# Attention start and tail: first rotary tables spread by TensorE from eight rows, last scores over seven PSUM banks, last sums inverted through TensorE

## What was changed

Start: of the first half of cos and sin only the eight different rows are loaded, on ACT's queue. DVE builds an 8 x 128 matrix of ones and zeros from the identity, PE spreads the rows over 128 partitions with two float32 matmuls ahead of the projections, and ACT copies them from PSUM. On SP's queue the query weights and the second half of x follow the first half of x directly; the second halves of the tables are loaded as before.

Tail: from score 216 (of 256) on, when the maxima are done, scores go round over the seven banks of max_ps and score_ps, four in a row, and each block of four applies runs in whole columns (512) behind them, where it ran in two halves of 256.

Last unit: the sums are brought to token order by four matmuls with `of_sum` (one column a head), DVE inverts them from PSUM, 16 matmuls with a broadcast column as weights and the identity as data spread them over the rows, and DVE multiplies from PSUM. The gather, the two transfers and POOL's product of this unit are gone.

```diff
+    ALONE = (UNITS - 1) * STEPS - 8
...
+        spread = sb("a_spread", [HD, P])
+        table_rows = [wqkv[0:HD, table, 0:N] for table in range(2)]
...
         def score_bank(what, n):
+            if what == "score" and n >= ALONE:
+                return (n - ALONE) % (MAX_BANKS + BANKS)
             return score_ring.index((what, n)) % BANKS
+
+        def scores_of(n):
+
+            bank = score_bank("score", n)
+            if n < ALONE:
+                return score_ps[:, bank]
+            return max_ps[:, bank] if bank < MAX_BANKS else score_ps[:, bank - MAX_BANKS]
...
         @block.sync
         def _(sp):
             sp.dma_start(w[:, 2:4], io["w0"][:, 2:4]).then_inc(weights_loaded[KEY], 16)
-            for k in range(2):
-                sp.dma_start(xt[:, k], io["xT"][:, k * N:(k + 1) * N]).then_inc(x_loaded[k], 16)
-                if k:
-                    sp.dma_start(w[:, 0:2], io["w0"][:, 0:2]).then_inc(weights_loaded[QUERY], 16)
-                sp.dma_start(cos[:, k * N:(k + 1) * N], io["cos0"][:, k * N:(k + 1) * N]).then_inc(cos_loaded[k], 16)
-                sp.dma_start(sin[:, k * N:(k + 1) * N], io["sin0"][:, k * N:(k + 1) * N]).then_inc(sin_loaded[k], 16)
+            sp.dma_start(xt[:, 0], io["xT"][:, 0:N]).then_inc(x_loaded[0], 16)
+            sp.dma_start(w[:, 0:2], io["w0"][:, 0:2]).then_inc(weights_loaded[QUERY], 16)
+            sp.dma_start(xt[:, 1], io["xT"][:, N:2 * N]).then_inc(x_loaded[1], 16)
+            sp.dma_start(cos[:, N:2 * N], io["cos0"][:, N:2 * N]).then_inc(cos_loaded, 16)
+            sp.dma_start(sin[:, N:2 * N], io["sin0"][:, N:2 * N]).then_inc(sin_loaded, 16)
...
-            gather_sums(UNITS - 1)
-            spread_inverses(UNITS - 1)
...
-            divide(UNITS - 1)
...
             act.dma_start(identf[:], io["ident"]).then_inc(ident_loaded, 16)
+            for table, rows in enumerate((io["cos0"], io["sin0"])):
+                act.dma_start(table_rows[table], rows[::HEADS, 0:N]).then_inc(rows_loaded, 16)
             act.dma_start(bias[:], io["bias0"]).then_inc(bias_loaded, 16)
...
+            def read_table(table):
+                act.wait_ge(tables_spread, table + 1)
+                nc.scalar.activation((cos, sin)[table][:, 0:N], score_ps[:, table], ACT.Copy).then_inc(tables_ready, 1)
...
+            for table in range(2):
+                read_table(table)
             take_high(0)
...
-                        nc.scalar.activation(probs[:, n % PROBS], score_ps[:, score_bank("score", n)], ACT.Exp,
+                        nc.scalar.activation(probs[:, n % PROBS], scores_of(n), ACT.Exp,
...
+            nc.vector.tensor_copy(spread[:].rearrange("k (d g) -> k d g", g=HEADS),
+                                  identf[0:HD, 0:HD].unsqueeze(2).broadcast_to([HD, HD, HEADS])).then_inc(spread_ready, 1)
...
                 dve.wait_ge(projected, i + 1)
-                dve.wait_ge(cos_loaded[k], 16)
+                if k:
+                    dve.wait_ge(cos_loaded, 16)
+                else:
+                    dve.wait_ge(tables_ready, 2)
                 nc.vector.scalar_tensor_tensor(out=cos_part[:, i % 2], in0=plain, scalar=bias[:, 2 * z:2 * z + 1],
                                                in1=cos[:, at], op0=ALU.add, op1=ALU.mult)
-                dve.wait_ge(sin_loaded[k], 16)
+                if k:
+                    dve.wait_ge(sin_loaded, 16)
...
-            for u in range(UNITS - 2, UNITS):
-                invert(u)
+            invert(UNITS - 2)
+            last = UNITS - 1
+            dve.wait_ge(sums_flipped, 1)
+            nc.vector.reciprocal(inverted[:, last % 2], max_ps[:, 0, 0:N * GH // P]).then_inc(inverted_ready, 1)
+            dve.wait_ge(inverses_spread, 1)
+            nc.vector.tensor_tensor(attended[:, last], outs[:, last % 2], max_ps[:, 1], ALU.mult).then_inc(attended_ready, 1)
...
+                if what == "score" and n >= ALONE:
+                    ring = MAX_BANKS + BANKS
+                    if n == ALONE:
+                        pe.wait_ge(max_read, SCORES // 2)
+                        pe.wait_ge(shift_copied, UNITS)
+                    if n >= ALONE + MAX_BANKS:
+                        pe.wait_ge(probs_ready, n - ring + 1 if n >= ALONE + ring else ALONE)
+                    return
...
-                if kb == 0 and part == 1:
+                alone = u * STEPS + kb * GH >= ALONE
+                if part == 1 and (kb == 0 or alone):
                     return
...
-                columns = slice(part * N // 2, (part + 1) * N // 2) if kb else slice(0, N)
+                columns = slice(part * N // 2, (part + 1) * N // 2) if kb and not alone else slice(0, N)
                 for at, h in enumerate(SCORE_HEADS):
                     n = u * STEPS + kb * GH + at
                     done = nc.tensor.matmul(out_ps[32 * h:32 * h + VW, columns], v[:, kb, unit_at(u)[0] * GH + h], probs[:, n % PROBS, columns],
-                                            start=(kb == 0), stop=(kb == CPB - 1 and part == 1))
-                    if part == 1 or kb == 0:
+                                            start=(kb == 0), stop=(kb == CPB - 1 and (part == 1 or alone)))
+                    if part == 1 or kb == 0 or alone:
                         done.then_inc(probs_used, 1)
+
+            def flip_last_sums():
+
+                pe.wait_ge(consts_loaded, (len(later) + 1) * 16)
+                pe.wait_ge(out_read, UNITS)
+                pe.wait_ge(max_read, SCORES // 2)
+                for qb in range(UQ):
+                    done = nc.tensor.matmul(max_ps[:, 0, qb * GH:(qb + 1) * GH], outs[:, (UNITS - 1) % 2, qb * P:(qb + 1) * P], held["of_sum"][:],
+                                            start=True, stop=True)
+                done.then_inc(sums_flipped, 1)
+
+            def spread_last_inverses():
+
+                pe.wait_ge(inverted_ready, UNITS)
+                for qb in range(UQ):
+                    for h in range(GH):
+                        of_head = inverted[:, (UNITS - 1) % 2, qb * GH + h:qb * GH + h + 1].broadcast_to([P, P // GH])
+                        done = nc.tensor.matmul(max_ps[32 * h:32 * h + 32, 1, qb * P:(qb + 1) * P], of_head, identf[:], start=True, stop=True)
+                done.then_inc(inverses_spread, 1)
...
             pe.wait_ge(warm_set, 1)
             for bank in range(2):
                 keep_warm(bank)
+            pe.wait_ge(spread_ready, 1)
+            pe.wait_ge(rows_loaded, 2 * 16)
+            for table in range(2):
+                nc.tensor.matmul(score_ps[:, table], spread[:], table_rows[table], start=True, stop=True).then_inc(tables_spread, 1)
             for i in range(len(SIDES)):
                 project(i)
...
-                        nc.tensor.matmul(score_ps[:, score_bank("score", n)], k_[rows_of(h), pair_of(j, h), kb * P:(kb + 1) * P],
+                        nc.tensor.matmul(scores_of(n), k_[rows_of(h), pair_of(j, h), kb * P:(kb + 1) * P],
                                          q[rows_of(h), pair_of(j, h), half * N:(half + 1) * N], start=True, stop=True).then_inc(scored, 1)
                         if at % 2 == 0:
                             beside(n + LEAD)
-                        elif kb > 0:
-                            apply(u, kb - 1, at // 2)
-                        elif u > 0:
-                            apply(u - 1, CPB - 1, at // 2)
+                        before = (u, kb - 1) if kb > 0 else (u - 1, CPB - 1)
+                        if at % 2 and n >= GH:
+                            if before[0] * STEPS + before[1] * GH < ALONE:
+                                apply(*before, at // 2)
+                            elif at == GH - 1:
+                                apply(*before, 0)
             for part in range(2):
                 apply(UNITS - 1, CPB - 1, part)
+            flip_last_sums()
+            spread_last_inverses()
```

More of the change, by code:

```diff
@@ L127, in attend @@
         outs, inverses = sb("b_outs", [P, 2, N]), xt
+        spread = sb("a_spread", [HD, P])
+        table_rows = [wqkv[0:HD, table, 0:N] for table in range(2)]
         x_loaded = [sem(f"a_x_loaded{k}") for k in range(2)]
-        cos_loaded, sin_loaded = [sem(f"a_cos_loaded{k}") for k in range(2)], [sem(f"a_sin_loaded{k}") for k in range(2)]
+        cos_loaded, sin_loaded, rows_loaded = sem("a_cos_loaded"), sem("a_sin_loaded"), sem("a_rows_loaded")
+        spread_ready, tables_spread, tables_ready = sem("a_spread_ready"), sem("a_tables_spread"), sem("a_tables_ready")
         weights_loaded = [sem(f"a_weights_loaded{z}") for z in range(2)]
@@ L150, in attend @@
         scored, probs_ready, probs_used = sem("b_scored"), sem("b_probs_ready"), sem("b_probs_used")
-        out_read = sem("b_out_read")
+        out_read, sums_flipped, inverses_spread = sem("b_out_read"), sem("b_sums_flipped"), sem("b_inverses_spread")
         attended_ready = sem("b_attended_ready")
@@ L164, in tile_at @@
             return u, i // GH // 2, i // GH % 2, i % GH
```

(2 more changed lines are left out.)

## What the kernel has to compute

```python
def _L0_attn_ref(x, wq, bq, wk, bk, wv, bv, wo, bo):
    h = NUM_HEADS            # 16
    hd = d // h              # 8
    q = x @ wq.T + bq
    k = x @ wk.T + bk
    v = x @ wv.T + bv
    ...
    cos = jnp.repeat(jnp.cos(freqs), 2, axis=-1)[None, None]
    sin = jnp.repeat(jnp.sin(freqs), 2, axis=-1)[None, None]
    q = q * cos + rotate_half(q) * sin
    k = k * cos + rotate_half(k) * sin
    scores = jnp.einsum('bhqd,bhkd->bhqk', q, k) / jnp.sqrt(jnp.float32(hd))
    attn = jax.nn.softmax(scores, axis=-1)
    out = jnp.einsum('bhqk,bhkd->bhqd', attn, v)
    out = out.transpose(0, 2, 1, 3).reshape(b, s, d)
    return out @ wo.T + bo
...
x = _layernorm(x + _L0_attn_ref(...), axis=-1)
x = _layernorm(x + _L0_ffn_ref(...), axis=-1)
x = _layernorm(x + _L1_attn_ref(...), axis=-1)
x = _layernorm(x + _L1_ffn_ref(...), axis=-1)
```

## Where the time went without the edit

| | us |
|---|---|
| time, median of 3 runs | 423.05 (422.81 to 423.20) |
| the profiled execution's own time | 423.27 |
| its span, slowest core (core 6) | 421.5 |
| spans of the other cores | 414.5 to 420.7 |
| PE / DVE / ACT / POOL busy | 362.1 / 258.9 / 250.4 / 77.4 |
| granted TensorE clock, mean of core 6 | 0.918 |

### One profiled run, no edit

One profiled execution on the slowest core, in us unless ns is written; L12 is line 12 of the kernel. 1 busy time (PEld: TensorE's weight loads), 2 busy tenths in 40 slices (PEclk: granted clock), 3 DMA queues, 4 the chain that ended last, 5 costly groups with the idle time before them and its releaser, 6 DMA issues. The chain is left out here.

```text
span 421.5 us, 6824 instructions; the slowest of 8 cores (414.5 to 421.5 us)
## 1 busy us (share of the span) xinstructions
PE 362.1 (86%) x2590; PEld 211.6 (50%) x2590; DVE 258.9 (61%) x458; ACT 250.4 (59%) x477; POOL 77.4 (18%) x97
## 2 busy tenths in 40 slices
PE   5888799999999999999971895889999999957771
PEld 1344333333333333333321764579999999956341
DVE  2598989899999999990000434444434645792336
ACT  1299188888888888889860242434454357612432
POOL 5311100010103070101012213422233241412000
PEclk9899889999999999999995999689999999985855
DMA  7100292000000000000000000000000000000000
GB/s 163 48 0 0 51 308 64 11 20 11 20 13 18 12 18 16 15 12 18 18 12 27 0 0 0 2 0 2 2 0 2 0 2 2 0 2 0 1 0 25
DMA packets 10704, 9.65 MB, mean 23 GB/s; under 512 B 4944, under 2 KB 7664, under 8 KB 10544
## 3 DMA queue, kind: packets, MB, share of 16 engines
q1 hardware_dynamic: 10384, 9.16, 7.7%
q10 hardware_dynamic: 288, 0.07, 0.1%
HBM read 8.70 MB, written 0.33 MB: 21 GB/s over the span
## 5 line engine op out<-in xcount | busy, mean ns | idle before, releaser
L412 DVE TENSOR_REDUCE b_half_max<-b_max_ps 128x2 f32<-128x1024 f32 x128 | 151.1, 1216 | 12.5 <-PE b_max_ps L468 12.3
L359 ACT ACTIVATE b_early<-b_score_ps 128x512 f32<-128x512 f32 x256 | 138.3, 598 | 27.1 <-PE b_score_ps L548 18.1
L548 PE MATMUL b_score_ps<-b_q,b_k 64*128 64x512 f32 x256 | 93.2, 459 | 1.3 <-DMA b_q<-b_shift_t 0.9
L468 PE MATMUL b_max_ps<-b_k,b_q 64*128 64x512 f32 x256 | 83.3, 463 | 4.0 <-DVE b_half_max L412 3.1
L511 PE MATMUL b_out_ps<-b_early,b_v 128*9 128x256 f32 (+1 forms) x960 | 77.9, 397 | 2.4 <-ACT b_outs L329 1.8
L548 PEld LDWEIGHTS b_score_ps<-b_q,b_k 64*128 64x128 f32 x256 | 39.5, 187 | 59.8 <-ACT b_early L359 47.5
L468 PEld LDWEIGHTS b_max_ps<-b_k,b_q 64*128 64x128 f32 x256 | 34.0, 188 | 13.6 <-DVE b_half_max L412 8.8
L272 POOL TENSOR_TENSOR held_attended<-b_outs,a_xt 128x512 f32<-128x512 f32 x8 | 10.2, 1275 | 164.1 <-DMA a_xt<-inverse_rows 164.1
L511 PEld LDWEIGHTS b_out_ps<-b_early,b_v 128*9 128x9 f32 x960 | 14.4, 88 | 44.4 <-issue 22.0
L924 ACT ACTIVATE d_qkv<-d_ps 128x256 f32<-128x256 f32 x32 | 12.0, 382 | 31.5 <-DVE d_by_sin L997 31.5
L1085 DVE SCALAR_TENSOR_TENSOR d_state<-d_state,held_keep,d_ps 128x512 f32<-128x512 f32 x14 | 10.5, 748 | 30.6 <-PE d_ps L1162 29.6
(11 more groups left out here) (167 smaller groups left out, 512.5 us busy)
## 6 DMA issues: line engine op xcount, KB each, us to landing
a_xt<-inverse_rows SPq DMA_DIRECT2D x8, 256.0 KB
b_wqkv<-in_wqkv SPq DMA_DIRECT2D x1, 1536.0 KB, 8.8
a_xt<-in_xT SPq DMA_DIRECT2D x2, 256.0 KB, 6.0
b_early<-in_cos SPq DMA_DIRECT2D x2, 256.0 KB, 6.5
b_early<-in_sin SPq DMA_DIRECT2D x2, 256.0 KB, 7.3
b_q<-b_shift_t SPq DMA_DIRECT2D x32, 4.0 KB
held_w<-in_w SPq DMA_DIRECT2D x2, 256.0 KB, 8.3
held_residual<-in_x SPq DMA_DIRECT2D x1, 512.0 KB, 3.9
```

The source lines that it names most:

```text
L359: nc.scalar.activation(probs[:, n % PROBS], score_ps[:, score_bank("score", n)], ACT.Exp, scale=float(1.0 / np.sqrt(np.float32(HD)))).then ...
L412: nc.vector.tensor_reduce(half_max[:, u % 2, qb, keys, at - 1:at + 1], max_ps[:, bank - 1:bank + 1], AX.X, ALU.max).then_inc(max_read, 1)
L468: nc.tensor.matmul(max_ps[:, m % MAX_BANKS], q[rows_of(hh), pair_of(j, hh), first:first + P], k_[rows_of(hh), pair_of(j, hh), keys * N:(ke ...
L548: nc.tensor.matmul(score_ps[:, score_bank("score", n)], k_[rows_of(h), pair_of(j, h), kb * P:(kb + 1) * P], q[rows_of(h), pair_of(j, h), h ...
```

## Timing with the edit

Faster: a run takes 1.5% less time than it did.

The changed kernel takes 416.16 us (median; 415.97 to 416.62), against 422.97 (422.81 to 423.20) in the same comparison: a ratio of 0.9852, 95% interval 0.9823 to 0.9881 (the two medians alone give 0.984). It is shorter by 6.8 us; 11.5 were forecast, and the time lies above the forecast range of 409.0 to 415.0. Since a change counts as faster only from 2% on, this one counts as the same, to which the forecast gave a chance of 0.02. Executions in which the cores of one die showed a lower granted clock and ran some per cent longer (one of the kernel before at 433.25 us, one of the kernel with the old start at 448.07) are left out of every comparison here. The profiled execution took 415.97 us, its span on the slowest core (now core 3) is 414.2, the other cores' are 411.1 to 413.9.

A forecast was written before the change was run, and what follows sets the result against it. Three places of the attention each set when the next stage starts, with DVE bounding the maxima and ACT the tail. 3.4 (start) + 1.4 (tail) + 5.9 (end) + 0.8 (output projection) = 11.5 us, hence 411.5 us, range 409.0 to 415.0.

The forecast's parts named there:

- The start: Start of the attention: query weights and x no longer behind the tables, so the first maximum tile comes 3.4 us earlier.
- the forecast mark of 17.6: Start of the attention: the time in us near which the maxima should begin, 3.4 us less than before.
- the way to the other side: Start and tail: table rows late, start loses 2 us, spreading cold at 6 us, tail TensorE-bound, 424.5 us; slower 0.02.
- The tail: Tail of the attention: ACT is the limit; seven banks let TensorE run ahead and close gaps between exponentials, 1.4 us.
- The last unit: End of the attention: sums to output projection in some 4.3 us instead of 10.15, saving 5.9 us.
- further 0.8 us: Output projection: TensorE idles less, so part of the slow first projection (5.32 against 3.84 us) comes back, 0.8 us.

## Review

### Why the gain came out at 6.8 us where 11.5 was forecast

The change made the kernel 6.8 us faster (423.0 to 416.2). The gain comes from the last unit and the tail of the attention, and it is held back by a start that became slower. Averaged over the eight cores of the profiled executions, the way from the last exponential to the output projection is 5.5 us shorter, the tail 2.8 us shorter, and the first maximum tile comes 2.3 us later. With the start of before put back the kernel took 413.35 us, so without the new start the change is worth 9.6 us. The gain is 1.5 to 1.6% of the time, less than the 2% from which a change counts as faster here, which the forecast had taken as nearly certain.

**The start was the step that failed.** It was forecast to bring the first maximum tile 3.4 us forward, and moved it 2.3 us back (19.33 to 21.60 in the mean). Two things were wrong in that term. The smaller is the core: 3.4 us came from the core whose tile was last, at 21.03; from the mean of the eight, 19.33, the forecast mark of 17.6 is only 1.7 us away. The larger is the spreading. The forecast had the loads right: with 512 KB less ahead of them, the query weights and the second half of x no longer hold a projection; with the spreading products placed behind the first projection, two cores' next projection waited for x until 9.10 and 9.30, near the 9 that was forecast. But it reckoned about 1 us for each of the two products and a delay of the first rotation of 1.5 us, and the delay was 4.4 us (8.45 to 12.8). Of that 3.2 us is the time from the start of the spreading to the start of the projection, 0.8 a longer way from there to the rotation, and 0.3 a later start of TensorE's chain, as the rows arrive at up to 6.62. The forecast named as the way to the other side that the rows land late and cost the start 2 us. A loss of that size came, but late rows are the smallest part of it.

**The reason is TensorE's clock level at that place.** On six of eight cores the two products took 3.74 to 3.78 us, as 1.2 GHz gives where 1.95 is the upper level, 2.4 GHz, and on those six the first product of the projection behind them took 2.07 or 2.08 us instead of 1.1. On the other two the spreading took 1.95 us, but TensorE fell back to the lower level behind it, on one at once and on the other 0.9 us later: the granted clock is 0.50 from 8 to 10 us on the first and from 10 to 12 us on the second. The granted clock in the records says 1.00 for the slow stretches of the first six, so there only the durations show the level. Moving the spreading behind the first projection, with no other edit, gave 1.98 us on all eight cores and a first rotation at 10.2, and the mean span over the cores fell by 2.6 us to that of the old start. Making the products 128 rows deep left them slow on five cores, so the rows do not decide that; but where they were fast, the clock held behind them on three of three cores, and behind fast eight-row products in front of the projections it fell back on six of six. The Trainium skill, "TensorE: Matmul & The Clock Gate", section "What's actually happening", puts it as "the default state is throttled, and activity releases the throttle"; these traces agree as to the 128-row products, behind which the duration falls from 1.9 to 1.02 us. How much of the loss is due to the eight rows and how much to the place in the order is not separated.

**From the first rotation on the start is a chain of its own length.** In the changed kernel DVE takes the four rotations back to back, and the first maximum tile comes 8.79 us after the first rotation (14.18 to 22.97 on one core, 11.02 to 19.81 on another). Before, the second projection's transfer broke that chain on six of eight cores; on the other two it took 8.80 us. So a microsecond lost ahead of the first rotation is lost in full, and even the better order, with the first rotation at 10.2, comes out at 19.0: level with the 19.1 to 19.3 of the old start, and no gain. Saving transfers pays only if the first rotation stays early as well.

**The tail gave twice what was forecast: 2.8 us for 1.4.** The forecast took ACT as the limit, at 2.07 us for four exponentials, and meant to win the gaps between them by more banks. ACT is indeed the limit of the changed tail, but its size was wrong: it ends an exponential every 0.49 us, before and after, so four cost 1.96 us in a full stream and 2.07 only from the first start to the last end. And the gaps do not come from the banks. The limit before was a loop: half of the applies waits for the fourth exponential, stands ahead of the next two scores, and their exponentials end the block, 2.23 us a turn. Seven banks with that old order left the tail at 23.8 us, to the tenth what it was; the same banks with four scores in a row and the applies behind them in whole columns brought 21.0, at 1.96 us a block, with ACT never idle and TensorE idle for 0.25 us a block. The new order with three banks was not run, nor were its two parts tried apart.

**The last unit was right in kind and nearly in size.** 5.9 us were forecast for it and 5.5 found in the mean. This is read from the traces; no run puts the last unit alone back. The four small products took 1.03 to 1.74 us, and the sixteen spreading ones, reckoned at 1.5, took 1.82 to 1.94 on seven cores and 1.08 on one. The forecast's further 0.8 us, from an output projection that would run less slowly, did not come: from its start to DVE's first sum it is 5.9 us before and 6.1 after. On the slowest core the granted clock over this stretch reads 0.71 before and 0.59 after:

```profile
229.85:235.20 5.35, 5.32 (x32) 5.13 (x32) 0.00 (x0) 0.00 (x0) 2.54 (x3) 0.71 0.01 3
```

```profile
223.95:230.30 6.35, 6.32 (x32) 6.14 (x32) 0.00 (x0) 0.00 (x0) 2.54 (x3) 0.59 0.00 0
```

These are the windows of the output projection's first half on the slowest core of each kernel, before first, then after (length; busy time of TensorE, its weight loads, DVE, ACT, POOL; granted clock; DMA share and GB/s). Shortening the idle time ahead of it did not bring the higher clock any sooner in these traces.

**The sum was also drawn on one core of one execution.** The forecast followed the slowest core, whose span ended 4.2 us above the mean of 417.3. A late first tile (21.03 against 19.33) and a retention stage 2.3 to 3.2 us longer than on the other cores stood in that number. After the change the slowest core is only 1.0 us above the mean of 413.2. Much of that narrowing is the choice of the execution: over six executions before and four after, the mean over the cores fell by 5.5 us (417.7 to 412.2) and the slowest core by 6.1 (420.5 to 414.5). The five stretches read from the profiled executions sum to 4.2 us, chiefly because the profiled execution of the changed kernel is the longest of its four in the mean over the cores, 413.2.

### What to carry to other kernels

Before work is put ahead of a chain to save a transfer, price it at the clock level that TensorE has at that place, and put it behind the first product that is ready anyway. Where two engines alternate with small idle gaps on both, look for a loop of waits before adding buffers: here four more banks alone gave none, and the same banks with a new order of issue gave 2.8 us. Take the cost of an instruction in a full stream from the distance of the ends, and not from the length of a group with a gap behind it. Read a mark on all cores, and the spans of more than one execution, before adding its change to the time of the slowest.

### What the runs showed of the hardware

Two transfers of 16 KB each, issued by 2.14 us on ACT's queue beside 1.3 MB on SP's, released the products at 5.6 to 6.6 us on six cores, some 3.4 to 4.5 us after issue.

In the tail, exponentials of 128x512 from PSUM ended 0.49 us apart whenever ACT had input, before the change as after it. Four behind a gap are recorded with 2.07 us in all (three distances of 0.49 and one duration of 0.60); in the changed tail, where ACT did not stand idle from 204 us on, four came every 1.96 us, while the recorded duration of one rose from 0.75 to 0.9 us and the durations overlapped. The recorded duration of one is thus not its cost in a full stream.

At the start, TensorE fell back to half clock behind eight-row products that had run at the upper level (1.95 to 2.07 us for two of 512 columns) on six of six cores, and behind 128-row ones of the same duration on none of three.

Eight-row float32 products of 512 columns took the time of 128-row ones at the upper level: 1.95 us for two of either. The Trainium skill, "TensorE: Matmul & The Clock Gate", section "Why this matters for your kernels", says the same of 32 rows against 128, and the trace agrees.
